# Delta-rule chain on two shared PSUM banks, and a second bank for the projections

## The edit

The chain's products now all lie in the two banks of `xo`: u, s, x (one slot, used again by each block) and o. The x product of a block is split in two: one with 64 columns for x, and from block 2 on another for the state's share of o. The bank of `cu` and `pj` become `pa` and `pb`; the waits of the projections and turns are named anew. o is computed ahead of s, and o of a pair is read by one VectorE operation, where there were two.

```diff
-        pj = ps("pj", [P, 512]); lv = ps("lv", [P, 2, 512]); wk = ps("wk", [P, 2, 512])
-        xo = ps("xo", [P, 2, 512]); cu = ps("cu", [P, 512])
+        pa = ps("pa", [P, 512]); pb = ps("pb", [P, 512]); lv = ps("lv", [P, 2, 512]); wk = ps("wk", [P, 2, 512])
+        xo = ps("xo", [P, 2, 512])
+        u_bank, s_bank, x_bank = xo[:, :, 0:DK], xo[:, 0, DK:2 * DK], xo[:, :, 2 * DK:3 * DK]
+        o_bank = lambda c: xo[:, :, (2 + c) * DK:(3 + c) * DK]
...
             def chain_x(b, s):
...
-                    pe.wait_ge(o_done.sem, o_done.at(0, b - 1))
-                    if b == 1:
-
-                        pe.wait_ge(gate_done, 1)
+                if s > FIRST:
+                    pe.wait_ge(o_mm.sem, o_mm.at(0, b, s - FIRST))
+                r, other, at = block_rows(q), block_rows(1 - q), s * C
                 for h in range(2):
-                    mm = nc.tensor.matmul(xo[:, h, s * Q:(s + 1) * Q], kq[p][rows(h), s * C:(s + 1) * C],
-                                          st[rows(h), :], start=True, stop=True)
+                    mm = nc.tensor.matmul(x_bank[r, h, :], kq[p][rows(h), at + q * Q:at + (q + 1) * Q], st[rows(h), :],
+                                          start=True, stop=True)
                 mm.then_inc(x_mm.sem, 1)
+                if s >= FIRST:
+                    for h in range(2):
+                        nc.tensor.matmul(o_bank(c)[other, h, :], kq[p][rows(h), at + (1 - q) * Q:at + (2 - q) * Q], st[rows(h), :],
+                                         start=True, stop=True)
...
             def turn_k(b):
                 pe.wait_ge(kr_up.sem, kr_up.at(0, b))
-                if b > 1:
-                    pe.wait_ge(acc_done.sem, acc_done.at(0, b - 1))
+                if b + 1 < HP:
+                    pe.wait_ge(kab_done.sem, kab_done.at(0, b + 1))
                 else:
-                    pe.wait_ge(kab_done.sem, kab_done.at(0, b + 1))
+                    pe.wait_ge(kh_copy.sem, kh_copy.at(0, b - 1))
                 for c in range(NC):
-                    mm = nc.tensor.transpose(pj[:, tile(c)], kr2[b % 2][:, tile(c)], ident[:, :])
+                    mm = nc.tensor.transpose(pa[:, tile(c)], kr2[b % 2][:, tile(c)], ident[:, :])
                 mm.then_inc(kh_mm.sem, 1)
...
             def prep_bb(b):
 
                 pe.wait_ge(norm_steps.sem, norm_steps.at(0, b))
-                if b:
-                    pe.wait_ge(bv_done.sem, bv_done.at(0, b))
                 for c in range(NC):
-                    mm = nc.tensor.transpose(pj[:, tile(c)], bk2[:, c, :], ident[:, :])
+                    mm = nc.tensor.transpose(pa[:, tile(c)], bk2[:, c, :], ident[:, :])
                 mm.then_inc(bb_mm.sem, 1)
...
                 if b:
+                    chain_o(b, 2)
                     chain_s(b, 2)
-                    chain_o(b, 2)
...
-            def take_o(b, q):
-
-                r, p = block_rows(1 - q), (b - 1) % 3
-                dve.wait_ge(o_mm.sem, o_mm.at(0, b, NS - FIRST - 1 + q))
-                if q == 0:
-
-                    dve.wait_ge(x_mm.sem, x_mm.at(0, b))
-                    dve.wait_ge(y_norm.sem, y_norm.at(0, b - 1))
-                part = (1 - q) * Q
-                nc.vector.tensor_tensor(view(yt, 0, [[DK, 2], [2 * DK, NCF], [1, DK]], Q, part),
-                                        view(xo, (FIRST + q) * Q, [[512, 2], [2 * Q, NCF], [1, DK]], Q, part),
-                                        view(rn[p], 2, [[1, 2], [2, NCF], [0, DK]], Q, part), ALU.mult).then_inc(o_done.sem, 1)
+            def take_o(b):
+
+                dve.wait_ge(o_mm.sem, o_mm.at(0, b))
+                dve.wait_ge(y_norm.sem, y_norm.at(0, b - 1))
+                nc.vector.tensor_tensor(view(yt, 0, [[DK, 2], [2 * DK, NCF], [1, DK]]),
+                                        view(xo, 3 * DK, [[512, 2], [DK, NCF], [1, DK]]),
+                                        view(rn[(b - 1) % 3], 2, [[1, 2], [2, NCF], [0, DK]]), ALU.mult).then_inc(o_done.sem, 1)
...
                 if more:
                     start_kq(b + 1)
-                if b:
-                    take_o(b, 0)
                 take_t(b, 5)
                 if b:
-                    take_o(b, 1)
+                    take_o(b)
```

More of the change, by code:

```diff
@@ L110 @@
     vector=dict(tT_start=1, tT_up=LEVELS - 2, norm_steps=4, bv_done=1, kab_done=1, kq_start=2, lvl_done=LEVELS,
-                kq_up=LEVELS, t_start=1, t_up=LEVELS - 1, x_done=NS - 1, o_done=2, s_done=NS - 1, y_sum=1,
+                kq_up=LEVELS, t_start=1, t_up=LEVELS - 1, x_done=NS - 1, o_done=1, s_done=NS - 1, y_sum=1,
                 y_recip=1, acc_done=1),
@@ L313, in stage_b @@
          mt, kh, st, xsb, us, yt, ysq, yss, ysd, yr, yn, yT, qk, qkd, ident64) = (tiles[k] for k in names)
-        pj = ps("pj", [P, 512]); lv = ps("lv", [P, 2, 512]); wk = ps("wk", [P, 2, 512])
-        xo = ps("xo", [P, 2, 512]); cu = ps("cu", [P, 512])
+        pa = ps("pa", [P, 512]); pb = ps("pb", [P, 512]); lv = ps("lv", [P, 2, 512]); wk = ps("wk", [P, 2, 512])
+        xo = ps("xo", [P, 2, 512])
+        u_bank, s_bank, x_bank = xo[:, :, 0:DK], xo[:, 0, DK:2 * DK], xo[:, :, 2 * DK:3 * DK]
+        o_bank = lambda c: xo[:, :, (2 + c) * DK:(3 + c) * DK]
         q_bank, k_bank, a_bank, v_bank = (
-            lambda b, own=own: pj if b else own for own in (wk[:, 0, :], wk[:, 1, :], xo[:, 1, :], lv[:, 0, :]))
-        beta_bank, gate_bank = cu, xo[:, 0, :]
+            lambda b, own=own, later=later: later if b else own
+            for own, later in ((wk[:, 0, :], pb), (wk[:, 1, :], pa), (xo[:, 1, :], pb), (lv[:, 0, :], pb)))
+        beta_bank, gate_bank = pb, xo[:, 0, :]
         scaled_wo, beta_mm, gate_mm, beta_sum, beta_sig, beta_done, gate_done, gated = (
@@ L394, in chain_u @@
                     pe.wait_ge(bv_done.sem, bv_done.at(0, b - 1))
+                    pe.wait_ge(o_done.sem, o_done.at(0, b - 1))
+                    if b == 1:
+                        pe.wait_ge(gate_done, 1)
                 else:
@@ L399, in chain_u @@
                     rhs = bv[p % 3][r, 0, h, :] if s == 0 else xsb[r, h, :]
-                    mm = nc.tensor.matmul(cu[r, h * DK:(h + 1) * DK], tT[p % 2][r, h, cols(c)], rhs, start=True, stop=True)
+                    mm = nc.tensor.matmul(u_bank[r, h, :], tT[p % 2][r, h, cols(c)], rhs, start=True, stop=True)
                 mm.then_inc(u_mm.sem, 1)
@@ L411, in chain_s @@
                 for h in range(2):
-                    mm = nc.tensor.matmul(cu[rows(h), P:P + DK], kh[p % 2][r, c, rows(h)], us[r, h, :], start=True, stop=True)
+                    mm = nc.tensor.matmul(s_bank[rows(h), :], kh[p % 2][r, c, rows(h)], us[r, h, :], start=True, stop=True)
                 mm.then_inc(su_mm.sem, 1)
@@ L422, in chain_o @@
                 for h in range(2):
-                    mm = nc.tensor.matmul(xo[other, h, s * Q:(s + 1) * Q], mt[p % 3][r, h, cols(c)], us[r, h, :],
+                    mm = nc.tensor.matmul(o_bank(c)[other, h, :], mt[p % 3][r, h, cols(c)], us[r, h, :],
                                           start=False, stop=True, skip_group_check=True)
@@ L478, in turn_k @@
                 pe.wait_ge(kr_up.sem, kr_up.at(0, b))
-                if b > 1:
-                    pe.wait_ge(acc_done.sem, acc_done.at(0, b - 1))
+                if b + 1 < HP:
+                    pe.wait_ge(kab_done.sem, kab_done.at(0, b + 1))
                 else:
-                    pe.wait_ge(kab_done.sem, kab_done.at(0, b + 1))
+                    pe.wait_ge(kh_copy.sem, kh_copy.at(0, b - 1))
                 for c in range(NC):
-                    mm = nc.tensor.transpose(pj[:, tile(c)], kr2[b % 2][:, tile(c)], ident[:, :])
+                    mm = nc.tensor.transpose(pa[:, tile(c)], kr2[b % 2][:, tile(c)], ident[:, :])
                 mm.then_inc(kh_mm.sem, 1)
             def prep_q(b):
-                pe.wait_ge(kh_copy.sem, kh_copy.at(0, max(b - 2, -1)))
+                if b == 1:
+                    pe.wait_ge(beta_sum, 1)
+                elif b in (2, 3):
+                    pe.wait_ge(bv_done.sem, bv_done.at(0, b - 1))
+                elif b:
+                    pe.wait_ge(acc_done.sem, acc_done.at(0, b - 3))
                 nc.tensor.matmul(q_bank(b)[:, LEAD:], wqka[:, 0, b, :], hT[:, 0, LEAD:], start=True, stop=True).then_inc(q_mm.sem, 1)
             def prep_k(b):
-                if b:
-                    pe.wait_ge(q_read.sem, q_read.at(0, b))
+                if b == 1:
+                    pe.wait_ge(kab_done.sem, kab_done.at(0, 0))
+                elif b:
+                    pe.wait_ge(kh_copy.sem, kh_copy.at(0, b - 2))
                 nc.tensor.matmul(k_bank(b)[:, :], wqka[:, 1, b, :], hT[:, 0, :], start=True, stop=True).then_inc(k_mm.sem, 1)
@@ L498, in prep_a @@
                 if b:
-                    pe.wait_ge(k_read.sem, k_read.at(0, b))
+                    pe.wait_ge(q_read.sem, q_read.at(0, b))
```

(59 more changed lines are left out.)

## The computation

```python
h = silu(conv(rmsnorm(x)))
q, k, v = h @ q_w, h @ k_w, h @ v_w              # per head, 64 wide; q and k normalised
alpha, beta = sigmoid(h @ alpha_w + alpha_b), sigmoid(h @ beta_w + beta_b)
def step(s, inp):                                # s: 64 x 64 state of a head
    qt, kt, vt, at, bt = inp
    s = s * at[..., None]
    u = jnp.einsum('bhd,bhdv->bhv', kt, s)
    s = s + bt[..., None, None] * (kt[..., None] * (vt - u)[..., None, :])
    return s, jnp.einsum('bhdv,bhd->bhv', s, qt)
_, y = lax.scan(step, s0, (q, k, v, alpha, beta))
y = y * rsqrt(mean(y * y) + eps) * head_norm_w   # per head
y = x + (y @ out_w) * gate
```

## The kernel as it stood

| | before |
|---|---|
| time, median of 2 runs | 483.76 us (482.57 to 484.94) |
| profiled execution: time, span of its slowest core | 482.72 us, 480.9 us |
| spans of the 8 cores | 472.9 to 480.9 us |
| PE busy, whole span | 412.0 us (86%), 6271 records |
| DVE, ACT, POOL busy | 315.1 (66%), 184.5 (38%), 160.1 us (33%) |
| PE busy from 128 to 252 us (inside stage b) | 109.60 of 124 us |
| DVE busy from 128 to 252 us | 91.65 of 124 us |
| granted PE clock, 128 to 252 us; 282 to 312 us | 1.00; 0.60 |

### Profiler output for the unedited kernel

The page is one execution under the profiler, slowest core; times in us unless marked ns, Lnnn a source line. Parts: engine busy times, 40 slices in busy tenths (PEclk is TensorE's granted clock), DMA queues, the critical chain, the costliest instruction groups (busy, mean ns, idle before and its releaser), DMA issues. The chain is left out here.

```text
span 480.9 us, 14716 instructions; the slowest of 8 cores (472.9 to 480.9 us)
## 1 busy us (share of the span) xinstructions
PE 412.0 (86%) x6271; PEld 309.3 (64%) x6271; DVE 315.1 (66%) x596; ACT 184.5 (38%) x410; POOL 160.1 (33%) x215
## 2 busy tenths in 40 slices
PE   3768898898897988988978899999996987987986
PEld 2347678687685775876857866547344876455764
DVE  4175777867867777678677631343797744997643
ACT  4525242342352433423521220123137675246843
POOL 2346566852832744627427310000130000310000
PEclk9979999998999999999997995599997898995999
DMA  7880000000000000000000000000000000000000
GB/s 189 250 253 25 1 4 3 3 3 3 3 4 3 3 3 3 3 3 3 5 2 3 4 3 0 0 1 0 0 1 0 2 1 0 1 0 0 1 0 18
DMA packets 8084, 9.66 MB, mean 20 GB/s; under 512 B 1066, under 2 KB 6612, under 8 KB 8020
## 3 DMA queue, kind: packets, MB, share of 16 engines
q1 hardware_dynamic: 8020, 8.73, 6.4%
HBM read 8.53 MB, written 0.20 MB: 18 GB/s over the span
## 5 line engine op out<-in xcount | busy, mean ns | idle before, releaser
L708 ACT ACTIVATE b_ysb<-b_wk 128x512 f32<-128x512 f32 x40 | 23.9, 597 | 69.4 <-PE b_wk L457 69.4
L457 PE MATMUL b_wk<-b_td,b_em 64*64 64x64 f32 x1280 | 48.3, 225 | 2.0 <-DVE b_em L867 1.7
L457 PEld LDWEIGHTS b_wk<-b_td,b_em 64*64 64x64 f32 x1280 | 43.1, 139 | 5.2 <-DVE b_em L867 4.0
L1844 POOL TENSOR_TENSOR d_qx<-d_qx,d_qc 128x1024 f32<-128x1024 f32 x6 | 14.1, 2349 | 93.7 <-DVE d_qx L1719 93.7
L704 ACT ACTIVATE b_us<-b_cu 64x128 f32<-64x128 f32 x64 | 17.3, 270 | 72.5 <-PE b_cu L400 72.3
L1118 POOL TENSOR_TENSOR b_mt<-b_mt,b_em 128x192 f32<-128x192 f32 x48 | 39.0, 813 | 14.7 <-DVE b_em L867 14.7
L442 PE MATMUL b_lv<-b_kq,b_kr 64*64 64x64 f32 x1536 | 37.5, 229 | 6.2 <-issue 2.9
L867 DVE TENSOR_TENSOR b_em<-b_lv,w_masks 128x512 f32<-128x512 f32 x48 | 32.6, 680 | 12.4 <-PE b_lv L442 11.8
L474 PE MATMUL b_wk<-b_ysb,b_tT 64*64 64x64 f32 x1024 | 38.6, 223 | 0.0
L442 PEld LDWEIGHTS b_lv<-b_kq,b_kr 64*64 64x64 f32 x1536 | 30.6, 138 | 11.2 <-DVE b_kq L882 5.8
L1132 POOL TENSOR_TENSOR b_kr<-b_kr,b_tot 128x256 f32<-128x256 f32 x40 | 26.9, 672 | 32.2 <-PE b_lv L442 32.2
(11 more groups left out here) (239 smaller groups left out, 937.1 us busy)
## 6 DMA issues: line engine op xcount, KB each, us to landing
w_wqkv<-in_wqkv_dram SPq DMA_DIRECT2D x2, 768.0 KB
w_ff<-in_ff_w_dram SPq DMA_DIRECT2D x3, 256.0 KB, 3.9
w_w<-in_w_dram SPq DMA_DIRECT2D x2, 341.0 KB
w_wv<-in_v_w_dram SPq DMA_DIRECT2D x1, 512.0 KB, 6.1
w_wo<-in_out_w_dram SPq DMA_DIRECT2D x1, 512.0 KB, 10.9
w_awo<-in_wo_dram SPq DMA_DIRECT2D x2, 256.0 KB
w_wqka<-in_k_w_dram SPq DMA_DIRECT2D x1, 448.0 KB, 6.8
w_wqka<-in_q_w_dram SPq DMA_DIRECT2D x1, 448.0 KB, 7.8
```

The lines of the kernel that those rows point to most:

```text
L457: mm = nc.tensor.matmul(wk[r, h, cols(c)], em[r, e_slot(l, h), cols(c)], td[b % 2][r, h, cols(c)], start=True, stop=True)
L708: nc.scalar.activation(ysb[:, :, :], wk[:, :, 0:TC], ACT.Copy).then_inc(y_copy.sem, 1)
```

## Timing with the edit

Faster: a run takes 4.1% less time than it did.

The changed kernel takes 462.76 us (median of 11 runs, 460.99 to 470.64), against 482.96 us before (median of 10 runs beside them): a ratio of 0.9594, 95% interval 0.9571 to 0.9616. It is faster by 4.1%, 20.2 us. In some executions of every kernel here the cores of one die ran at a lower granted clock and the time was some per cent longer; medians and ranges include them, ratios leave them out.

The account below looks back on a forecast made before the run. In the eight head-pair steps TensorE executes about 88% of the time, queue in order, so its waits are the time to win. 483.8 - 9.6 - 1 + 1.5 was given as 471.7, shaded by 2.3 to 474 us, range 468.5 to 480.5.

Parts of the forecast that it names:

- two waits of TensorE on the one bank: Turn of beta (7.2 us) and turn of k (4.6 and 1.0 us): 12.8 us of waits, three quarters kept, 9.6 us won.
- x product split in two: x product of the chain: splitting adds records, but hardly time; eight new records at 0.022 us each, no term in the sum.
- one read of o for two: VectorE's read of o: frees about 0.5 us per step, half of it filled a gap; 1 us won in all.
- o ahead of s in the last chain: Last chain, nothing hides it: o delays the state by some 0.3 us per step, five steps, 1.5 us lost.
- writing o beside reads of x: Split product's o half, written while VectorE reads x from the same two banks: unpriced by any row, forecast shaded by 2.3 us.
- strongest way to slower: Serial chain of 56 x products: each such shared-bank read or write stalls 0.3 us, costing 17 us, giving about 491 us.

## Looking back

### Why the prediction missed: the main gain sized nearly right, the second one taken for nothing

**The outcome.** The prediction said 474 us, range 468.5 to 480.5; the kernel takes 462.76 us. The direction was right, the size was half. Its sum was also added wrongly: 483.8 - 9.6 - 1 + 1.5 is 474.7, not 471.7, and with the 2.3 us on top its own terms give 477.0 us, so that the slip hid 3 us of the error. Two things make the 19.0 us that stage b's loop lost, as runs with one part each show. Putting the two old waits back into the changed kernel cost 11.2 us (473.98 us). Splitting the x product alone, in the kernel before, won 7.9 us of the loop (473.92 us, against 482.40 beside it). The step of the loop, from one turn of k to the next, tells the same: 32.18 us before, 29.63 after; 1.74 us of it are the waits and 0.83 the split.

| term | predicted | measured |
|---|---|---|
| two waits of TensorE on the one bank | -9.6 us | -11.2 us |
| x product split in two | 0 | -7.9 us |
| one read of o for two | -1 us | 0.00 us per step, -0.37 us once |
| o ahead of s in the last chain | +1.5 us | +0.22 us per plain block, about 0 in all |
| writing o beside reads of x | +2.3 us | none |

**The waits: right, a little too cautious.** The prediction saw that the turn of beta and the turn of k waited only because one bank was shared, 12.8 us, and kept three quarters. It was 11.2 of 12.8 us, 87%. The wait of the turn of k cost its full face: with it alone put back the step grew by 0.93 us, and its 5.6 us were in six steps (the whole loop grew by 6.1). The wait of the turn of beta showed 7.2 us in seven; with it alone put back the step grew by 0.80 us and the loop by 5.2, since a part was made good before the end of the step. Of the two waits only some 0.2 us per step was not kept, where the prediction set a quarter aside for waits for VectorE.

**The split: the step that failed.** The prediction said that splitting the x product "adds records, but hardly time", and compared the 0.44 us from the first start to the last end of the 128-column product with the pace of 32 small records. That counts what happens inside a product and leaves out what happens around it. The two products spend about the same inside: 0.17 us from first to last start before, 0.13 after. But around the product of 64x128 form among products of 64x64 form 0.15 us went by in front and 0.20 us behind, and no neighbour's record ever lay inside it: 0.52 us from the last record before it to the first behind it. Split, the same stretch is 0.23 to 0.48 us long, and in four blocks of the step it holds five to seven records of the neighbours as well. That is up to 0.3 us of TensorE per x product, seven times in a step; 0.83 us of it reached the step's end. Much of the rest became waits for VectorE: TensorE waited 1.2 us for VectorE's x from 128 to 252 us before, and 4.4 us with the split alone. With x announced to VectorE only after the second half, the step was 31.38 us against 31.36, so that the gain is TensorE's time and not the chain's. The Trainium skill, in TensorEngine Tiling (Array Packing), Tiling Modes, says that changing the tiling mode, unlike changing the tile, drains TensorE; by that rule a 64x128 product between 64x64 ones drains it twice, and the gaps of 0.15 and 0.20 us agree. That the gaps are such drains is the page's reading. The runs show that the 0.20 us behind go with the form; of the gap in front this is shown less well, since in the split kernels one or two blocks have 0.12 or 0.14 us there with no change of form.

It could have been read ahead of the change. In the timeline before, the x product starts at 176.87, its four records start within 0.17 us, and the next product starts only at 177.24, behind the 0.44 us group that seems to cover the gap. The busy share of TensorE, 86% before and after, hides it, because a record's drawn duration (0.22 us) is four times the 0.053 us from one of its starts to the next.

**The single read of o: no gain.** Reading o with two operations again left the step at 29.63 us. It was half a microsecond of VectorE in front of a wait of 0.54 us. Only ahead of the last chain, once, did the second read delay an x product, by 0.37 us. That kernel took 464.24 us, 1.5 more; the step does not show where the rest comes from.

**o ahead of s: charged about rightly, but paid back.** Inside the loop the order weighs nothing: the changed kernel with both waits back (31.37 us) steps like the old kernel with the split (31.36 us), so that order, shared banks and single read come to nothing together. In the last chain at the low clock a plain block took 3.77 us where it took 3.55, and 3.54 in the old kernel with the split alone: 0.22 us, near the 0.3 us that the prediction charged, because the state now comes later and TensorE waits 0.39 us for it. What the prediction left out is the block that also holds an output projection. There o, which had stood alone behind the projection, now overlaps with s, and the block took 4.89 us in place of 5.28. From the last turn of k to the end of the last projection the two about cancel: 34.0 us after, 33.9 in the old kernel with the split alone, 34.2 to 35.8 before, all on cores at the low clock.

**The shared banks: no stall.** The prediction's strongest way to slower was a stall of 0.3 us at each access to a shared bank. The reads kept their length: x 281 before and 282 ns after, u 270 and 272, s 269 and 270. The Trainium skill, in PSUM — Partial Sum Buffer, PSUM bank collisions raise a hardware error, says that the hardware neither arbitrates nor stalls two engines on one bank and the same partitions, but raises an error, so that the program has to keep them apart; the trace agrees so far as no access got longer. The kernel keeps them apart by its order: x is read on the 64 partitions that the o half does not write, and o stands before s because VectorE reads s on all 128 partitions while TensorE goes on.

**What is left.** The loop accounts for 19.0 of 20.2 us; where the last 1.2 us lie is not shown. And a part of the 19.0 is the clock's. In the profile before, seven of the eight cores had one short stretch of the low clock between 110 and 250 us, ahead of the loop's last step, in which every kernel here has one. It cost one step about 1.45 us (33.6 instead of 32.2 in most); the eighth ran the loop in 247.0 us, the median was 247.9. The changed kernel had none ahead of that last step, nor had the old kernel with the split alone; over all seven profiled kernels with the split, one core of 56 had one. So up to 0.9 of the 7.9 us put down to the split are this stretch. That it goes away with the split is what the traces show; no run tests why.

### What to carry to other kernels

A wait of an in-order TensorE on a shared bank, with the next engine idle right behind it, is worth nearly its face: 11.2 of 12.8 us here. Price a matmul from the last start before it to the first start behind it, not by its duration: a lone product of another form among small ones had 0.15 us in front and 0.20 us behind, and two products of the neighbours' form with the same work were cheaper than one. What a new order costs in the plain part of a chain can be won back where TensorE has other work in between: look at both kinds of block. Merging two operations of another engine wins nothing where that engine waits behind them, as VectorE did here. And add up the terms a second time.

### What the runs showed of the hardware

The clock of the last chain decides 5 us. In it TensorE runs one small chain with dummy products beside it, and its clock fell to the lower level, 1.2 GHz, on some cores early and on some late. After the change, core 6 had a mean of 0.88 of the full clock and core 4 of 0.66 over the same stretch (window: us, busy of PE, PEld, DVE, ACT, POOL, granted clock, DMA):

```profile
262.00:290.00 28.00, 26.66 (x193) 17.09 (x194) 8.01 (x24) 4.34 (x14) 0.87 (x2) 0.88 0.01 2
```

```profile
262.00:290.00 28.00, 26.82 (x182) 18.07 (x181) 7.82 (x23) 4.10 (x13) 1.12 (x2) 0.66 0.01 2
```

Core 6 went from the last turn of k to the end of the projection in 28.8 us, the other seven in 34.0 us; the spans are 455.5 and 461.4 us. By the records TensorE was busy for 95 and 96% of the stretch. With the wait of the turn of beta put back, the clock fell late on all eight cores (28.7 to 28.9 us), and the kernel took 3.9 us more than the changed one where the loop alone had grown by 5.2. With the wait of the turn of k put back it fell late too in the profiled execution (28.6 us on most cores), and the kernel took 463.9 us, 1.2 more, where the loop had grown by 6.1. So a difference of some us between whole kernels may be the last chain's clock, and the step is the safer measure.
